# fp16 head and tail pairs for the first dense layers and the filter products of an eleven-stage graph network

**Profiler page.** How to read it: one execution, slowest core, us unless ns; L and a number is a source line. 1 busy time by engine, 2 the same in 40 slices (tenths; PEclk the granted TensorE clock), 3 DMA queues, 4 the chain that set the end, 5 groups by cost and what they waited for, 6 DMA issues and landing times.

```text
span 2149.1 us, 33759 instructions
## 1 busy us (share of the span) xinstructions
PE 2115.0 (98%) x13556; PEld 1193.2 (56%) x13556; DVE 1160.5 (54%) x2412; ACT 480.7 (22%) x874; POOL 47.6 (2%) x114
## 2 busy tenths in 40 slices
PE   6999999999999999999999999999999999999998
PEld 5889999944445444444444444554454444444444
DVE  7898888744335334433753764574353353343356
ACT  7988877511002101100210100010000000000000
POOL 0000000000000000000000000000000000000000
PEclk9999999999999999999999999999999999999999
DMA  9999999746653663665366356466637636746793
GB/s 353 385 367 340 334 309 301 260 194 219 240 210 118 244 249 142 211 246 201 139 244 250 114 216 252 162 219 258 242 118 269 262 135 225 266 170 231 257 368 129
DMA packets 114169, 507.58 MB, mean 236 GB/s; under 512 B 12768, under 2 KB 18272, under 8 KB 70112
## 3 DMA queue, kind: packets, MB, share of 16 engines
q1 hardware_dynamic: 112096, 499.14, 64.0%
q0 software_dynamic: 1920, 6.29, 0.9%
HBM read 434.08 MB, written 71.30 MB: 235 GB/s over the span
## 4 chain that ended last, share of the span: by engine, by line
PE 93%; DVE 4%; ACT 2%; issue 1%; POOL 0%; DVEq 0%; POOLq 0%; ACTq 0%
PE bank L1015 27%; PE bank L1016 27%; PE bank L1017 27%; PE bank L1026 4%; PE bank L1111 2%; PE bank L1089 2%; PE bank L1096 2%; PE bank L1144 1%; ACT ysum L563 1%; DVE blocks L733 0%; ACT blocks L595 0%; DVE y_part L773 0%; DVE blocks L739 0%; PE bank L1142 0%; PE bank L1140 0%
## 5 line engine op out<-in xcount | busy, mean ns | idle before, releaser
L1015 PE MATMUL bank<-blocks,x_parts 128*128 128x512 f16 (+1 forms) x3836 | 1182.0, 323 | 10.3 <-DVE blocks L739 7.7
L1016 PE MATMUL bank<-blocks,x_parts 128*128 128x512 f16 (+1 forms) x3836 | 1182.0, 323 | 0.0
L1017 PE MATMUL bank<-blocks,x_parts 128*128 128x512 f16 (+1 forms) x3836 | 1181.3, 323 | 0.0
L773 DVE SCALAR_TENSOR_TENSOR y_part<-bank,x_undo,y_part 128x512 f32<-128x512 f32 x545 | 408.4, 749 | 714.8 <-PE bank L1017 714.5
L1015 PEld LDWEIGHTS bank<-blocks,x_parts 128*128 128x128 f16 x3836 | 376.4, 98 | 303.7 <-issue 16.7
L1016 PEld LDWEIGHTS bank<-blocks,x_parts 128*128 128x128 f16 x3836 | 376.3, 98 | 298.2 <-issue 21.9
L1017 PEld LDWEIGHTS bank<-blocks,x_parts 128*128 128x128 f16 x3836 | 376.4, 98 | 292.2
L649 ACT ACTIVATE x_parts<-x_f,x_scale 128x512 f16<-128x512 f32 x80 | 57.8, 722 | 647.7 <-DVE x_scale L716 647.7
L739 DVE TENSOR_TENSOR blocks<-bank,blocks 128x512 f16<-128x512 f32 x256 | 172.1, 686 | 39.1 <-ACT blocks L595 37.1
L1026 PE MATMUL bank<-ident,blocks 128*128 128x128 f32 x1024 | 158.6, 279 | 15.2 <-DVE blocks L733 15.2
L595 ACT ACTIVATE blocks<-bank 128x512 f16<-128x512 f32 x256 | 149.9, 596 | 58.0 <-PE bank L1026 54.5
(11 more groups left out here) (86 smaller groups left out, 777.5 us busy)
## 6 DMA issues: line engine op xcount, KB each, us to landing
blocks<-adjT SPq DMA_DIRECT2D x343, 1024.0 KB, 4.8
blocks<-adj SPq DMA_DIRECT2D x128, 512.0 KB, 6.3
adjT<-blocks SPq DMA_DIRECT2D x256, 256.0 KB, 5.7
x_f<-x POOLq DMA_DIRECT2D x16, 256.0 KB, 5.2
x<-x_f POOLq DMA_DIRECT2D x8, 256.0 KB, 4.0
result<-x_f SPq DMA_DIRECT2D x8, 256.0 KB, 4.7
mat<-mats SPq DMA_DIRECT2D x1, 704.0 KB, 13.0
vec<-rowvecs SPq DMA_DIRECT2D x1, 256.0 KB, 5.9
```

The costliest lines, as they stand in the source:

```text
L773: nc.vector.scalar_tensor_tensor(y_part[:, i, :], src, x_undo[:, s % 2, c:c + 1], y_part[:, i, :], ALU.mult, ALU.add).then_inc(s_evict, 1)
L1015: nc.tensor.matmul(to, x_parts[:, s % 2, k, 0, :], head, start=start, stop=False)
L1016: nc.tensor.matmul(to, x_parts[:, s % 2, k, 0, :], tail, start=False, stop=False)
L1017: return nc.tensor.matmul(to, x_parts[:, s % 2, k, 1, :], head, start=False, stop=stop)
```

**Starting point.**

| what | before |
|---|---|
| time, median of 3 | 2151.53 us (2151.18 to 2151.77) |
| the profiled execution's own time | 2150.93 us |
| its span in the profile | 2149.1 us |
| TensorE (PE) busy | 2115.0 us, 98% |
| VectorE (DVE) busy | 1160.5 us, 54% |
| ScalarE (ACT) busy | 480.7 us, 22% |
| share of TensorE in the chain that ended last | 93% |
| fp32 matmul records of layers 1 and 2 (L1089, L1096) | 80 each, two for one matmul |

**Task.**

```
u = x                                    # L0: three rounds of two MLPs
for _ in range(3):
    v = mlp(adj @ u, uv_W1..3, uv_b1..3) # stages 0, 2, 4 ("uv", "uv", "uv_norm")
    u = mlp(adj @ v, vu_W1..3, vu_b1..3) # stages 1, 3 (the last u is not used)
x = layernorm(x + v)
def mlp(x, ...):                         # a = leaky relu
    x = a(x @ W1 + b1); x = a(x @ W2 + b2); return a(x @ W3 + b3)
x = layernorm(x + relu(inv_deg * (A' @ x) @ W.T + b))           # L1: "conv1"
x = layernorm(x + x @ Wself.T + (adj @ x) @ Wneigh.T + b)       # L2: "conv2"
h = relu(adj @ (f1[:, None] * (adj @ (x @ W1))))                # L3: "filter1", "relu"
x = layernorm(x + adj @ (f2[:, None] * (adj @ (h @ W2))))       #     "filter2", "out"
```

**Modification.** Fp16 pairs in place of fp32.

In stages 1 to 4 layer 1 becomes three fp16 matmuls (head x head, head x tail, tail x head) in place of one fp32 matmul, and in stages `filter1` and `filter2` each of a chunk's four small products does. For that `z` is split: ScalarE writes its head (`z_head`), then VectorE its tail (`z_tail`), where VectorE alone wrote an fp32 `z` before. The scale is one power of two for a stage, found at its first chunk by four small operations (`z_scales`). The row factors that were multiplied into `z` come after layer 1 now, in an operation of VectorE (`rowed`) between the matmul and ScalarE's bias and leaky relu; in the filters they are folded into the filter's operation. The matrices' scales and pairs are made in the first sweep. Stage 0 is left as it is.

```
+            def z_head(f):
+                s, i = f // CHUNKS, chunk_of(f)
+                act.wait_ge(s_zscale, nth(SCALED, s, 0) // CHUNKS)
+                act.wait_ge(s_evict, evictions(N0 + min(START[f] + 1, NPROD)))
+                z_free(act, f)
+                nc.scalar.activation(z_pair[:, 0, :], y_part[:, i, :], ACT.Copy,
+                                     scale=z_scale[:, 0:1]).then_inc(s_zhead, 1)
...
             def layer1(f):
...
+                if f >= CHUNKS:
+                    act.wait_ge(s_rowed, k - CHUNKS)
+                    nc.scalar.activation(h1[:, :], h1[:, :], ACT.Prelu, bias=column(STAGES[s][:2] + "_b1"),
+                                         alpha=SLOPE).then_inc(s_h1, 1)
+                    return
...
             for n in range(-1, NPROD + STEPS):
+                for f, at in finishing(n):
+                    if at == 0 and kind_of(f) in SCALED and f >= CHUNKS:
+                        z_head(f)
...
+            def matrix_largest():
+                nc.vector.tensor_reduce(part_mat_max[:, :], mat[:, :, :], axis=AX.X, op=ALU.max,
+                                        apply_absolute_value=True).then_inc(s_pmatmax, 1)
...
+            def z_scales(s):
...
+                nc.vector.tensor_reduce(largest_undo[:, :], x_undo[:, s % 2, :], axis=AX.X,
+                                        op=ALU.max).then_inc(s_largest, 1)
+                dve.wait_ge(s_largest, k)
+                nc.vector.tensor_scalar(z_undo[:, :], largest_undo[:, :], 2.0 ** 15, None, ALU.mult).then_inc(s_zundo, 1)
+                dve.wait_ge(s_zundo, k)
+                nc.vector.tensor_scalar(z_scale[:, :].bitcast(i32), z_undo[:, :].bitcast(i32), -1.0, MIRROR,
+                                        ALU.mult, ALU.add).then_inc(s_zscale, 1)
+                nc.vector.tensor_tensor(lin_undo[:, :], z_undo[:, :], mat_undo[:, b:b + 1], ALU.mult).then_inc(s_linundo, 1)
+
+            def z_tail(f):
+                s, i = f // CHUNKS, chunk_of(f)
+                dve.wait_ge(s_zscale, nth(SCALED, s, 0) // CHUNKS)
+                dve.wait_ge(s_zhead, nth(SCALED, s, f % CHUNKS) - CHUNKS)
+                nc.vector.scalar_tensor_tensor(z_pair[:, 1, :], y_part[:, i, :], z_scale[:, 0:1], z_pair[:, 0, :],
+                                               ALU.mult, ALU.subtract).then_inc(s_z, 1)
+
+            def rowed(f):
+                s, i = f // CHUNKS, chunk_of(f)
+                k = nth(MLP, s, f % CHUNKS)
+                dve.wait_ge(s_linundo, nth(SCALED, s, 0) // CHUNKS)
+                dve.wait_ge(s_mm1, k)
+                dve.wait_ge(s_mm2, k - 1)
+                nc.vector.scalar_tensor_tensor(h1[:, :], m0[:, :], lin_undo[:, 0:1], undo_row[:, i, :],
+                                               ALU.mult, ALU.mult).then_inc(s_rowed, 1)
...
                 for f, at in finishing(n):
                     if at == 0:
-                        z_of(f)
+                        if f >= CHUNKS and f % CHUNKS == 0 and kind_of(f) in SCALED:
+                            z_scales(f // CHUNKS)
+                        if f >= CHUNKS:
+                            z_of(f)
+                for f, at in finishing(n):
+                    if at == 1 and f >= CHUNKS and kind_of(f) in MLP:
+                        rowed(f)
...
             def layer1(f):
...
-                nc.tensor.matmul(m0[:, :], m(STAGES[s][:2] + "_W1"), z[:, :], start=True, stop=True).then_inc(s_mm1, 1)
+                if f < CHUNKS:
+                    nc.tensor.matmul(m0[:, :], m(STAGES[s][:2] + "_W1"), z[:, :], start=True, stop=True).then_inc(s_mm1, 1)
+                    return
+                if k > CHUNKS + 1:
+                    pe.wait_ge(s_rowed, k - CHUNKS - 1)
+                pe.wait_ge(s_mattail, 1)
+                a = PAIRED.index(STAGES[s][:2] + "_W1")
+                nc.tensor.matmul(m0[:, :], mat_pair[:, a, 0, :], z_pair[:, 0, :], start=True, stop=False)
+                nc.tensor.matmul(m0[:, :], mat_pair[:, a, 0, :], z_pair[:, 1, :], start=False, stop=False)
+                nc.tensor.matmul(m0[:, :], mat_pair[:, a, 1, :], z_pair[:, 0, :], start=False,
+                                 stop=True).then_inc(s_mm1, 1)
...
-                        last = nc.tensor.matmul(to, z_j, m("L3_W1" if kind == "filter1" else "L3_W2"),
-                                                start=True, stop=True)
+                        a = PAIRED.index("L3_W1" if kind == "filter1" else "L3_W2")
+                        head, tail = z_pair[:, 0, j * P:(j + 1) * P], z_pair[:, 1, j * P:(j + 1) * P]
+                        nc.tensor.matmul(to, head, mat_pair[:, a, 0, :], start=True, stop=False)
+                        nc.tensor.matmul(to, head, mat_pair[:, a, 1, :], start=False, stop=False)
+                        last = nc.tensor.matmul(to, tail, mat_pair[:, a, 0, :], start=False, stop=True)
```

More of the change, by code:

```diff
@@ L43 @@
 COLS = ["uv_b1", "uv_b2", "vu_b1", "vu_b2"]
+PAIRED = ["vu_W1", "uv_W1", "L3_W1", "L3_W2"]
+SCALED = ("uv", "vu", "uv_norm", "filter1", "filter2")
 ROWVECS = ["uv_b3", "vu_b3", "L1_b", "L2_b"]
@@ L295, in build @@
         row_exp = sb("row_exp", [P, 1], f32)
-        row_undo = sb("row_undo", [P, ROWS], f32)
+        row_undo = sb("row_undo", [P, TILES], f32)
+        mat_pair = sb("mat_pair", [P, len(PAIRED), 2, FEAT], f16)
+        part_mat_max = sb("part_mat_max", [P, len(MATS)], f32)
+        mat_max = sb("mat_max", [P, len(MATS)], f32)
+        mat_exp = sb("mat_exp", [P, len(MATS)], f32)
+        mat_undo = sb("mat_undo", [P, len(MATS)], f32)
+        mat_scale = sb("mat_scale", [P, len(MATS)], f32)
+        largest_undo = sb("largest_undo", [P, 1], f32)
+        z_undo = sb("z_undo", [P, 1], f32)
+        z_scale = sb("z_scale", [P, 1], f32)
+        lin_undo = sb("lin_undo", [P, 1], f32)
         row_scale = sb("row_scale", [P, ROWS], f32)
@@ L309, in build @@
         z = sb("z", [P, CHUNK], f32)
+        z_pair = z[:, :].bitcast(f16).rearrange("p (a n) -> p a n", a=2)
         h1 = sb("h1", [P, CHUNK], f32)
@@ L358, in build @@
         s_evict = sem("bank_added")
+        s_pmatmax = sem("part_matrix_max_ready")
+        s_matmax = sem("matrix_max_ready")
+        s_matexp = sem("matrix_exponent_ready")
+        s_matundo = sem("matrix_undo_ready")
+        s_matscale = sem("matrix_scale_ready")
+        s_mathead = sem("matrix_heads_ready")
+        s_mattail = sem("matrix_pairs_ready")
+        s_largest = sem("largest_undo_ready")
+        s_zundo = sem("z_undo_ready")
+        s_zscale = sem("z_scale_ready")
+        s_linundo = sem("linear_undo_ready")
+        s_zhead = sem("z_head_ready")
+        s_rowed = sem("layer1_rows_unscaled")
         s_zalpha = sem("alpha_z_ready")
@@ L446, in evictions, with z_free @@
             return whole + max(0, n - N0)
+        def z_free(eng, f):
+            if f and kind_of(f - 1) in MLP:
+                eng.wait_ge(s_mm1, nth(MLP, (f - 1) // CHUNKS, (f - 1) % CHUNKS))
+            elif f:
+                eng.wait_ge(s_lin, f)
         def x_of(s, i):
@@ L539, in _ @@
                 reduce_max(f + 2)
+                if f == 0:
+                    pool.wait_ge(s_pmatmax, 1)
+                    nc.gpsimd.partition_all_reduce(mat_max[:, :], part_mat_max[:, :], P, AMAX).then_inc(s_matmax, 1)
                 if STAGES[s] == "conv2":
@@ L580, in diagonal @@
                 nc.scalar.activation(diag[:, j, :], ident[:, :], ACT.Copy,
-                                     scale=row_undo[:, j:j + 1]).then_inc(s_diag, 1)
+                                     scale=row_undo[:, t:t + 1]).then_inc(s_diag, 1)
             def heads(t, q):
@@ L602, in before_in_ring, with matrix_heads @@
                 return CHUNKS * t0 + q0 + 1
+            def matrix_heads():
+                act.wait_ge(s_matscale, 1)
+                for a, name in enumerate(PAIRED):
+                    b = MATS.index(name)
+                    last = nc.scalar.activation(mat_pair[:, a, 0, :], m(name), ACT.Copy, scale=mat_scale[:, b:b + 1])
+                last.then_inc(s_mathead, 1)
+            def z_head(f):
[5 more added lines that the diff above has]
+                                     scale=z_scale[:, 0:1]).then_inc(s_zhead, 1)
             def layer1(f):
@@ L685, in _ @@
                         x_head(i - 1)
+                    if (t, q) == (2 * ROWS + 1, 3):
+                        matrix_heads()
                     if (j, q) == (3, 5):
@@ L726, in row_scales @@
                     dve.wait_ge(s_ascaled, t - ROWS + 1)
-                power_of_two(row_mean[:, :], TOP - SHRINK, row_exp[:, :], row_undo[:, j:j + 1], row_scale[:, j:j + 1],
+                power_of_two(row_mean[:, :], TOP - SHRINK, row_exp[:, :], row_undo[:, t:t + 1], row_scale[:, j:j + 1],
                              s_rexp, s_rundo, s_rscale, t + 1)
@@ L746, in degrees @@
                 dve.wait_ge(s_rsum, i + 1)
-                nc.vector.tensor_tensor(degree[:, rows(i)], row_sum[:, :], row_undo[:, :], ALU.mult).then_inc(s_deg, 1)
```

(42 more changed lines are left out.)

**Outcome.** The changed kernel takes 2172.56 us (median of four, 2172.41 to 2173.11) against 2151.36 us before: 21.2 us more, a ratio of 1.01 with a 95% interval of 1.0088 to 1.0112. The prediction said 2163 us, 2147 to 2174.

A forecast was written before the change was run, and what follows sets the result against it. The prediction took TensorE, 98% busy, to bound the kernel. It summed 27 us lost less 10 gained to some 14 to 17 us slower, shaded to 2163 us, range 2147 to 2174, with a 0.70 chance of slower.

The forecast's parts named there:

- TensorE sets the end, and any wait before it is lost in full: Whole kernel: TensorE is 98% busy with 93% of the chain of waits; work leaving it is gained in full.
- close chunks have a margin of 0.7 us: Chunks three products apart, about 12: layer 2 due 0.2 us sooner, path longer, about 1.1 us late, 13 us in all.
- the normalised MLP stage may lose 2 us more: The MLP stage with normalisation: a possible further loss of 2 us, added to that of the chunks three products apart.
- TensorE saves 10.4 us: Three fp16 passes replace four: 6.9 us from 32 first layers, 3.5 us from 16 groups of filter products.
- `z` comes 0.25 us late in filters and lone chunks: 16 filter chunks and some 20 MLP chunks standing alone: TensorE waits about 0.25 us for `z`, 8 to 9 us.
- 3 to 4 us for the scales and the preparation: Scales at the first chunk of five stages and the matrices' pairs in the first sweep: 3 to 4 us lost.
- the sum may be shaded for waits that hide each other: Final sum: 14 to 17 us slower, lowered to a forecast of 2163 us because waits may hide each other.

**Why the prediction was right, and what in it was off.**

The direction and the mechanism were right, and the time, 2172.6 us, lies in the range of 2147 to 2174 us, at its upper end. The loss, 21.2 us, is nearly twice the 11.5 us that the forecast of 2163 us means.

Times of single layers are given here as slots. A slot is the time in which TensorE works on a small layer, or waits for it, between two products, counted from the start of the last matmul of a product plus 0.2155 us (the distance of two fp16 matmuls) to the start of the first matmul of the next product.

**The main cause.** In 18 chunks of the four MLP stages, layer 2 waits on TensorE for the activation of layer 1: its slots grew by 20.9 us, and the time by 21.2 us. All else, 3.3 us lost ahead of 462 us and 2.0 us gained in layer 1 and the filters, leaves 1.3 us in the profiled executions, whose spans differ by 22.2 us. Thirteen of the 18 are chunks that follow three products apart ("close chunks"); in 12 of them layer 2 came 1.15 us late and in one 1.43 us. For those the change lengthened one line of work that runs through VectorE and ScalarE in two places: the split of `z` (a ScalarE and a VectorE operation in place of one) and the row factors on VectorE behind layer 1. That line is closed by the queue of ScalarE, in which the activation of layer 1 stood behind the feature head of the chunk before (the operation that writes the fp16 head of the new features). In one close chunk the row factors, its input, were done at 658.90 us, but the feature head waited for its scale until 659.38 us, and the activation began at 660.00 us. With the row-factor operation, and the factors with it, left out, the wait of a close chunk fell from 1.15 to 0.55 us (2159.9 us); with `z` made in one operation and layer 1 in fp32, to 0.38 us (2159.0 us); with the two ScalarE operations exchanged and all work kept, to 0.11 us (2158.5 us); with the filters alone changed, to nothing (2152.6 us). Each addition overruns the slack without the other, and neither is the whole cause.

**That TensorE sets the end, and any wait before it is lost in full: held.** The slots on TensorE and the start of the first layer 1 of stage 1 account for the difference of the spans to 0.1 us in the changed kernel and in the four made from it.

**That close chunks have a margin of 0.7 us, layer 2 is due 0.2 us sooner, the path grows by 1.6 us, and about 12 chunks come 1.1 us late: held.** Measured were 13 chunks, 12 at 1.15 us and one at 1.43 us, 15.3 us where 13 were forecast, and a path 1.54 us longer. The margin is read from two things in one trace of the kernel before: the activation ended at 661.20 us (660.53 + 0.67), and layer 2 began 0.73 us later.

```profile
661.93 1.02 PE L1096 MATMUL bank<-h,mat 128*128 128x512 f32 x2
```

**That the normalised MLP stage may lose 2 us more: mis-sized.** That stage, stage 4, lost 1.11 us at layer 2 in five chunks, 5.6 us, and 0.45 us at layer 1 in the same five, 2.3 us. There the normalisation stands on VectorE between the tail of `z` and the eviction that precedes the row factors:

```profile
1053.91 0.75 DVE L884 SCALAR_TENSOR_TENSOR z<-y_part,z_scale,z 128x512 f16<-128x512 f32 x1 [0.91 <-ACT z L652]
...
1055.74 1.11 DVE L977 TENSOR_SCALAR x_f<-y,mean,rstd 128x128 f32<-128x128 f32 x4
...
1057.43 0.74 DVE L893 SCALAR_TENSOR_TENSOR h<-bank,lin_undo,undo_row 128x512 f32<-128x512 f32 x1
...
1058.20 0.72 ACT L660 ACTIVATE h<-h,col 128x512 f32<-128x512 f32 x1 [2.71 <-DVE h L893]
...
1058.98 1.12 PE L1228 MATMUL bank<-h,mat 128*128 128x512 f32 x2 [0.84 <-ACT h L660]
```

The timeline of the changed kernel shows the activation waiting for the row factors themselves. So the exchange on ScalarE left this loss at layer 2 as it was, 1.11 us a chunk, and taking the row-factor operation away removed it.

**That TensorE saves 10.4 us: a little too much, and most of it given back.** An undelayed layer 1 takes 0.648 us in place of 0.859, 6.7 us for 32, as forecast (6.9 us). An undelayed filter group takes 0.76 in place of 0.89, which makes 2.1 us for 16, not 3.5: a ratio taken from 512 columns was used for products of 128. Since `z` came late, only 1.6 and 0.4 us of that stayed.

**That `z` comes 0.25 us late in filters and lone chunks, 8 to 9 us, with 3 to 4 us for the scales and the preparation: too much.** The delay was 0.12 us in eight filter groups and 0.09 us in ten MLP chunks, and about 0.4 to 0.5 us at the first chunk of a stage (six stages, not five), where the four small scale operations come first: 4.6 us in all, and with the 2.3 us of stage 4 at layer 1 6.8 us. The 0.25 us compared two times with different beginnings: 1.65 us from the end of the eviction to the end of `z`, and 1.42 us from the start of the old `z` to the matmul. In the filter chunk that it was read from, the eviction ended at 1592.87 us and `z` began at 1592.98 us; counted from the eviction's end, 1.65 less 1.53 us leaves the 0.12 us that was measured. The preparation cannot be told from nothing: with it and the filters' pairs alone, the time was 2152.6 us, a ratio of 0.9997 to 1.0015.

**That the sum may be shaded for waits that hide each other, to 2163 us: the step that failed.** The terms summed to a net loss of 14 to 17 us, and then 3 to 5 us were taken off without any row behind it. The delays of different chunks stand at different products on one saturated engine, and here they added: in the slots they came to 18.8 us net. That the sum before the shading came near is in part luck: the close chunks and stage 4 cost 8 us more than their terms (15.3 and 7.8 us against 13 and 2), and the late `z`, the scales and the preparation 6 to 8 us less (4.6 us against 11 to 13). Another 3.3 us of the profiled execution fell before the first of these chunks. Of that, 1.4 us is the start: GpSimd's work on the identity began at 12.14 us in place of 10.71. From there to the first layer 1 of stage 1 it was 448.2 us before and 450.1 us after, and 448.3, 448.3, 449.7 and 450.0 us in the four further kernels, which all make the same preparation. So at least most of it comes and goes without the preparation; what sets it stays open.

The Trainium skill, "FP8 and Floating Point Precision", section "TensorE Precision Notes", says that true fp32 takes four passes through the array. The traces agree: 0.86 us for 512 columns is four times 0.2155 us, and the three fp16 passes take 0.648 us, three quarters of it.

**What to carry to other kernels.**

Where one engine is saturated and the others hand work around it in fixed order, count the slack of the whole line of work before operations are added to a half-idle engine: VectorE was busy 54% of the time here and ScalarE 22%, and one more operation of 0.7 us on each, in every chunk of four stages, cost 21 us: in 18 of the chunks the engine that sets the end had to wait. Look for the point where an operation that is ready stands in a queue behind one that is not; the exchange of two instructions gave 14 us back without any work removed. And do not shade a sum of delays on a saturated engine without a row that shows them overlap: here they added.

**What the runs showed that was not expected.**

Short waits hardly show as idle time. In the changed kernel with `z` made in one operation and layer 1 in fp32, layer 2 lost 6.9 us by the distances between matmul starts, 0.32 to 0.38 us in nearly all of the 18 chunks; the view of TensorE's waits named 0.5 us, once. One matmul record lasts 0.38 us and the next starts 0.2155 us after it, so up to about 0.17 us of a gap lies under the record before it, and a wait shows up in the weight load (idle for 0.61 us before the layer 2 that begins at 666.32 us) and in the longer record of the fp32 matmul (1.12 in place of 1.02 us). The busy time of TensorE was likewise no witness: 2115.0 us before, 2114.0 us after. The Trainium skill, "Perfetto Trace Analysis", section "Identifying the Most-Contended Engine", says that the busy share of matmuls is not a good measure of how close a kernel is to its roofline, because pipelined instructions look smaller in the trace. This trace agrees on the measure, by these two numbers in spans 22.2 us apart, but not on the reason: a record of 0.38 us looks larger than the 0.2155 us that it adds. The distances between starts gave the balance to 0.1 us.

The share of TensorE in the chain that ended last does not measure the loss either. It was 93% before and 87% after, 130 us of the span for a loss of 22 us, and 86% with the row-factor operation left out, which made the kernel 12.7 us faster.

Single chunks lost 0.28 to 0.56 us more than their like at layer 2 (one or two in the changed kernel and in each of the three made from it that keep a part of its change in stages 1 to 4). In the changed kernel such a chunk's head of `z` began 1.11 us after the eviction in place of 0.83. What held it is open.
